# The copy of each scanned piece's last column: ScalarE in place of GpSimd

**Profile.** One profiled execution on the slowest core, in us unless ns is written; L12 is line 12 of the kernel. 1 busy time (PEld: TensorE's weight loads), 2 busy tenths in 40 slices (PEclk: granted clock), 3 DMA queues, 4 the chain that ended last, 5 costly groups with the idle time before them and its releaser, 6 DMA issues.

```text
span 5749.8 us, 53173 instructions
## 1 busy us (share of the span) xinstructions
PE 3981.1 (69%) x12984; PEld 1903.9 (33%) x12984; DVE 4640.6 (81%) x3901; ACT 3475.2 (60%) x3784; POOL 3865.7 (67%) x2948
## 2 busy tenths in 40 slices
PE   6766666668676666666867666666677766666667
PEld 4422222234442222222444222222244322222223
DVE  4499999994449999998444999999844499999984
ACT  3477777752447777775244777777524477777742
POOL 2189898980218989897021998998702199899870
PEclk8888898899888988989988898998998889899898
DMA  0121122210012212221001121222100112122110
GB/s 23 30 66 64 64 65 65 65 48 8 7 35 61 66 61 68 63 65 47 8 7 35 63 64 64 66 65 63 46 9 7 38 64 66 64 63 66 62 43 6
DMA packets 108690, 279.16 MB, mean 49 GB/s; under 512 B 21892, under 2 KB 21892, under 8 KB 107236
## 3 DMA queue, kind: packets, MB, share of 16 engines
q1 hardware_dynamic: 107908, 271.91, 15.5%
q10 hardware_dynamic: 448, 3.54, 0.2%
HBM read 262.39 MB, written 5.90 MB: 47 GB/s over the span
## 4 chain that ended last, share of the span: by engine, by line
DVE 33%; issue 31%; PE 26%; POOL 4%; ACT 4%; DVEq 1%; DMA 0%; POOLq 0%; ACTq 0%; SPq 0%
PE psum L746 14%; DVE work L1186 13%; DVE psum L1172 8%; PE psum L916 5%; DVE work L1133 3%; DVE work L1148 2%; POOL work L456 2%; PE psum L825 2%; DVE work L1196 1%; PE psum L794 1%; PE psum L898 1%; POOL work L475 1%; DVE work L1070 1%; DVE small L1060 1%; PE psum L881 1%
## 5 line engine op out<-in xcount | busy, mean ns | idle before, releaser
L456 POOL TENSOR_TENSOR work<-work 128x768 f32<-128x768 f32 x1152 | 2148.0, 1870 | 54.4 <-ACT work L665 54.4
L916 PE MATMUL psum<-work,packed_weights 128*128 128x512 f32 (+1 forms) x4608 | 1937.8, 549 | 94.1 <-DVE work L1157 46.9
L898 PE MATMUL psum<-b_c_split_rows,state_selectors 96*128 96x512 bf16 x3312 | 900.5, 357 | 1311.8 <-DVE work L1186 1238.3
L656 ACT ACTIVATE work<-work,neg_a 128x768 f32<-128x768 f32 x1152 | 1026.3, 929 | 1013.9 <-PE psum L916 1010.4
L1186 DVE TENSOR_TENSOR_SCAN work<-work,small,psum 128x768 f32<-128x768 f32 x768 | 1387.9, 1807 | 41.8
L475 POOL TENSOR_TENSOR work<-work,c_rows_spread 128x768 f32<-128x768 f32 x648 | 1175.5, 1814 | 120.3 <-DVE work L1186 117.3
L916 PEld LDWEIGHTS psum<-work,packed_weights 128*128 128x128 f32 x4608 | 888.4, 214 | 934.9 <-issue 822.2
L1172 DVE TENSOR_TENSOR psum<-work,psum 128x768 f32<-128x768 f32 x1152 | 1082.7, 940 | 43.4 <-PE psum L898 25.7
L665 ACT ACTIVATE work<-work,small,neg_a 128x768 f32<-128x768 f32 x1152 | 1077.0, 1015 | 7.4 <-DVE work L1148 2.3
L898 PEld LDWEIGHTS psum<-b_c_split_rows,state_selectors 96*128 96x128 bf16 x3312 | 227.1, 102 | 1929.7 <-DVE work L1186 1666.6
L1186 DVE TENSOR_TENSOR_SCAN work<-work,psum 128x768 f32<-128x768 f32 x384 | 670.9, 1747 | 9.1 <-ACT work L656 3.3
(11 more groups left out here) (138 smaller groups left out, 3821.6 us busy)
## 6 DMA issues: line engine op xcount, KB each, us to landing
c_rows_spread<-c_rows SPq DMA_DIRECT2D x1296, 192.0 KB, 3.3
b_c_split_rows<-work SPq DMA_DIRECT2D x48, 144.0 KB, 3.6
scan_input<-in_x SPq DMA_DIRECT2D x4, 864.0 KB, 6.5
out<-work ACTq DMA_DIRECT2D x4, 864.0 KB, 4.9
c_rows<-dt_and_c_rows SPq DMA_DIRECT2D x4, 576.0 KB, 5.0
work<-in_xpw SPq DMA_DIRECT2D x4, 258.0 KB, 2.7
packed_weights<-in_pack SPq DMA_DIRECT2D x1, 979.5 KB
b_c_split_rows<-in_masks SPq DMA_DIRECT2D x4, 236.2 KB
```

The source lines that it names most:

```text
L456: nc.gpsimd.tensor_tensor(ring(G, t), ring(G, t), u(UX[r % 2], PC), ALU.mult)\
L656: f(ring(A, t), u(DL[r % 2], PC), ACT.Exp, scale=NA[:, k:k + 1]).then_inc(a_ready.sem, 1)
L898: last = mm(PS[:, bank + c0 // 512, 0:cw], spread, PBC[:, 2 * which + s, at + c0:at + c0 + cw], start=True, stop=True)
L916: last = mm(PS[:, Y_BANK + c0 // 512, 0:cw], ident, ring(A, t)[:, c0:c0 + cw], start=(n == 0), stop=(n == NSTATE - 1), skip_group_check=True)
```

**Starting point.**

| | before |
|---|---|
| median of 3 runs | 5746.82 us (5742.38 to 5749.06) |
| the profiled execution: time, span | 5751.57 us, 5749.8 us |
| TensorE busy | 3981.1 us (69%) |
| VectorE busy | 4640.6 us (81%) |
| ScalarE busy | 3475.2 us (60%) |
| GpSimd busy | 3865.7 us (67%) |
| granted TensorE clock, mean | 0.891 |

**Task.**

```python
xs = jnp.stack([xf, xf[..., ::-1], xt, xt[..., ::-1]], axis=1)
dbc = jnp.einsum('bkcl,krc->bkrl', xs, x_proj_w)
dlt, b, c = (dbc[:, :, :R], dbc[:, :, R:R + N], dbc[:, :, R + N:])
dlt = jnp.einsum('bkrl,kdr->bkdl', dlt, dt_proj_w) + dt_proj_b[None, :, :, None]
dlt = jax.nn.softplus(dlt)
dA = dlt[..., None] * A_log[None, :, :, None, :]
phi = jnp.exp(-jnp.cumsum(dA, axis=3))
dbx = dlt[..., None] * jnp.swapaxes(b, 2, 3)[:, :, None] * xs[..., None]
h = phi * jnp.cumsum(dbx / (phi + 1e-12), axis=3)
y = jnp.einsum('bkdln,bknl->bkdl', h, c) + Ds[None, :, :, None]
```

**Patch.** GpSimd no longer copies the last column after a scan. ScalarE copies it instead when its ring comes round, 12 pieces later: ahead of the guard that overwrites the piece it waits for the scan of it, copies the column with an activation of type Copy, waits for its own copy, and then writes the guard. What VectorE waits for before a scan is the same semaphore with the same count. 192 pieces of each image have a column to copy (`carries`), 768 in all.

```diff
                 def after_scan(t):
 
                     r, n = divmod(t, NSTATE)
-                    if carries(t):
-                        alone(pool, (scanned, scanned.at(b, t + 1)))
-                        last = G[t % RING] + (0 if r // 3 % 2 else PC - 1)
-                        nc.gpsimd.tensor_copy(CARRY[:, n:n + 1], U[:, last:last + 1]).then_inc(carried.sem, 1)
                     if n in BY_POOL:
 
                         turn, k = divmod(by_pool(t), CRING)
@@ -661,7 +657,12 @@
                         if t >= RING:
                             act.wait_ge(*product(b, t - RING))
                             if carries(t - RING):
-                                act.wait_ge(*saved(b, t - RING))
+                                old = t - RING
+                                m = old % NSTATE
+                                last = G[old % RING] + (0 if old // NSTATE // 3 % 2 else PC - 1)
+                                act.wait_ge(scanned.sem, scanned.at(b, old + 1))
+                                f(CARRY[:, m:m + 1], U[:, last:last + 1], ACT.Copy).then_inc(carried.sem, 1)
+                                act.wait_ge(*saved(b, old))
                         f(ring(G, t), u(CS[r % 2], PC), ACT.Sigmoid, scale=NA[:, k:k + 1], bias=small(LNC, 128))\
                             .then_inc(g_ready.sem, 1)
```

**Forecast.** The prediction took VectorE to bound the scan, counted about 12 us back from its waits for GpSimd's product and nothing for ScalarE's copies: 5746.8 - 12 = about 5735 us, range 5705 to 5760.

**Outcome.** Run time went down by 1.7%.

| | before | after |
|---|---|---|
| median | 5747.94 us (5742.38 to 5751.12, 4 runs) | 5649.55 us (5645.42 to 5657.31, 4 runs) |
| ratio, 95% interval | | 0.9832 [0.9816, 0.9847] |

What follows compares the result with a forecast made beforehand.

Steps and rivals of the forecast that it cites:

- VectorE bounds the scan: In 800 us of the scan VectorE is busy 790.70 us, ScalarE 584.67 and GpSimd 727.27; all of the change lies there.
- A faster GpSimd can give back only what VectorE now waits: In the scan, taking copies off GpSimd gains only where VectorE waits for GpSimd's product: 17.0 us in all, 13 times.
- the wait that was to pay: VectorE's wait in the scan for GpSimd's product, 17.0 us, of which about 12 us was expected back.
- 12 of the 17.0 us of VectorE's waits for GpSimd's product come back: VectorE waits 17.0 us, 13 times, for GpSimd's product in the scan; most, about 12 us, was expected back.
- GpSimd is freed of a wait of 227.1 us: GpSimd's idle time ahead of the copy: gone for seven states of sixteen, back ahead of the product for nine.
- ScalarE pays for nothing: ScalarE takes 768 copies at 0.27 us, about 207 us more, while idle 215 of 800 us; nothing counted for it.
- up to 9.7 us: On ScalarE, a block of eight guards, 7.46 us before, grows to at most this with the copies.
- GpSimd's wait for the guards: Strongest way to slower: longer guard blocks reach VectorE through GpSimd's 54.4 us wait with a tenth of 207 us: about 5767 us.

**Why the prediction was wrong.**

**The main cause.** Moving the one-column copies from GpSimd to ScalarE gave 98 us because three VectorE instructions per run, which read both inputs from SBUF, spend much of their busy time waiting for GpSimd, and without the copies GpSimd stood so that they waited less. `log1p`, `dlt` and the cumulative sum fell from 475.8 to 392.4 us, 83.4 of the 84.7 us that VectorE's busy time lost; `log1p` alone went from 188.0 to 126.6. Of the 83.4 us, 82.1 lie in the runs in which GpSimd had copied columns; in the others, without the first instance of each image, the three took 99.7 us before and 98.4 after. That the long ones wait for GpSimd shows at their ends: in six variants of the kernel 404 of 432 `log1p` took over 1.0 us, and all 404 ended 0.81 to 0.87 us after a GpSimd instruction did. With `log1p` and `dlt` made to read one input from PSUM (and a part of what they compute left out), they took 0.95 and 0.96 us in place of 2.61 and 2.03, and the kernels with and without the move were 31 us apart in place of 98.

The Trainium skill (SBUF — State Buffer, "Who interferes with whom") states that a VectorE instruction with two SBUF inputs contends with a GpSimd instruction that reads SBUF, and one with at most one SBUF input does not, outside the 2-port modes. The trace agrees on both: the scans of the pieces, with an operand in PSUM, stayed between 1.72 and 1.82 us in all 1152 instances of either kernel, while `log1p` ranged from 0.95 to 6.54 us. The Trainium skill (SBUF — State Buffer, "SBUF: two separate sides") says that whichever of the two starts first holds the shared pair of ports for the whole instruction while the other blocks. The waiting agrees with that, but who is let in next was not always the one that had waited: of 93 `log1p` that began in the first 0.4 us of a long GpSimd instruction, over six variants of the kernel, 85 let at least one later one by as well (an instance of 6.07 us let two by); of the 263 that began after 0.8 us, 32 did. The kernel before had 34 such later instructions in all, the changed one 14.

**VectorE bounds the scan.** Right: it was busy 790.70 us of the 800 that were read, and 90.5 of the 94.3 us by which the profiled spans differ came off the scans. But not all of that busy time was work, as the next step shows.

**"A faster GpSimd can give back only what VectorE now waits."** This step failed, and it is the one that made the forecast miss. It took VectorE's busy time as work and only its idle time as what can be given back. A busy interval in the profile includes the wait for the other engine inside an instruction. The trace of before showed it: `log1p`, the same instruction 72 times, took 0.95 us with no long GpSimd instruction under way, 2.14 in the median, 6.54 at most. A bound from the shortest instances was there: the three instructions took 475.8 us, against 72 x (0.95 + 0.96 + 1.74) = 263, so 213 us could be had at most. The forecast's sum had no term for this; it measured 83.4 us. That the kernel came out faster, as forecast, was luck: the wait that was to pay gave 1.9 us.

**12 of the 17.0 us of VectorE's waits for GpSimd's product come back.** This term was too large by six times. The waits are VectorE's at its product with B, for GpSimd's product of the guard with dlt x; moving the copies took 1.9 us off them (17.0 to 15.1). The waits on TensorE gave 2.7 (25.7 to 23.0).

**GpSimd is freed of a wait of 227.1 us.** Mostly not freed. GpSimd waited for scans 227.1 us ahead of the copy and 117.3 ahead of its product with C, 344.4 in all; after the move it waited 307.9 ahead of the product. The second of these waits in the kernel before:

```profile
POOL work L475 <- DVE work L1186: 117.3, 70, 4.4
```

With the wait put back on GpSimd, and the copy left on ScalarE, the kernel took 5655.32 us, against 5649.55 without it. The near equality hides two moves: `log1p` took 14.1 us less than in the changed kernel, `dlt` and the cumulative sum together 15.9 more.

**ScalarE pays for nothing.** Right. The copy takes 0.187 us, 143.7 in all, and a guard starts every 1.15 us where one started every 0.93: 0.22 us for a copy, for a forecast of 0.27. (The forecast's block of "up to 9.7 us" is by its own terms 7.46 + 8 x 0.27 = 9.6; nothing in its sum hangs on it.) ScalarE had been waiting 1010.4 us for TensorE's sums ahead of its decays and now waits 768.5. GpSimd's wait for the guards rose from 54.4 to 83.0 us and reached VectorE in nothing that the rows show.

**What stays open.** Why GpSimd, freed of the copies, falls into the better places, and how much of that is owed to their load on it. The size of the gain goes by place. Moving `log1p`, `dlt` and the cumulative sum one piece earlier made the kernel with copies on GpSimd slower by 28.6 us and changed the one without by less than can be told from none. Putting off the copies of seven states in sixteen, all still on GpSimd, cost 46 us though the copies' busy time fell from 162.8 to 126.8 us. Most of the 98 us lie in 24 instances of one place in the sequence: `log1p` in the second run of each set fell from 111.9 to 44.7 us, and in the first run it rose from 46.6 to 53.8. No run shows why it fell there. But the kernels without copies on GpSimd were the faster in each of the arrangements compared, and their `log1p`, `dlt` and cumulative sum together stood at 383 to 394 us against 476 to 523, as long as all had both inputs in SBUF. That ScalarE's new copies moved GpSimd, and not their absence from it, was not tried by a run. The trace speaks against it: in the runs in which GpSimd had no copies in either kernel, ScalarE copied 9 to 11 columns in the 40 us before `log1p`, and the three instructions kept their time (99.7 and 98.4 us).

**What to carry to other kernels.**

Busy time of an engine can be waiting. For each group, compare its mean with its shortest instance; where VectorE instructions with both inputs in SBUF spread from 0.95 to 6.5 us beside a busy GpSimd, price a change of GpSimd by that spread too, not only by VectorE's idle time. The surest cure here was one operand in PSUM: every instance then took 0.95 or 0.96 us, and even with the copies on GpSimd the kernel that had it in two instructions took 5608.93 us (it left out part of the computation, so it is a measure and not a version). An edit of GpSimd's order that adds no work can cost 46 us by where it makes GpSimd meet VectorE.

**What the runs showed of the hardware.**

- A VectorE instruction with both inputs in SBUF that met a long GpSimd instruction ended 0.81 to 0.87 us after the end of a GpSimd instruction, in all 404 instances of `log1p` over 1.0 us; the wait counts as its busy time.
- A waiting VectorE instruction does not always get its turn at the end of GpSimd's instruction. Begun 0.20 us into one of GpSimd's it took 4.29 us, through two; begun 0.22 us in, 6.07 us, through three; begun 1.49 us in, 1.16 us.
- GpSimd pays in its turn: two of its 1.8 us instructions took 4.31 us where a VectorE instruction came between.
- Making one input of `log1p` and `dlt` come from PSUM moved part of the wait to the next instruction with two SBUF inputs: the cumulative sum rose from 141.7 to 180.4 us.
- ScalarE's copy of one column costs 0.22 us between two activations of 128x768, the wait for its own result included, and no load of another table came with it.
